# A two-layer attention kernel: its beginning in chunks, and items, queries and minus the maxima of the first attention placed anew

**Profiler page.** One profiled execution on the slowest core, in us unless ns is written; L12 is line 12 of the kernel. 1 busy time (PEld: TensorE's weight loads), 2 busy tenths in 40 slices (PEclk: granted clock), 3 DMA queues, 4 the chain that ended last, 5 costly groups with the idle time before them and its releaser, 6 DMA issues.

```text
span 2245.2 us, 35828 instructions
## 1 busy us (share of the span) xinstructions
PE 2099.1 (93%) x12074; PEld 934.2 (42%) x12074; DVE 1741.8 (78%) x2794; ACT 1757.7 (78%) x2387; POOL 1226.4 (55%) x763
## 2 busy tenths in 40 slices
PE   5899999999999999999999999899999999999997
PEld 2444444444444444444444443333333333333334
DVE  5677777787787777777777775789999999999913
ACT  1588888888888888888888888268878888888882
POOL 1477777777777687687687688332113025006003
PEclk8799999999999999999999999679999999999998
DMA  3000000000000000000000000000000000000000
GB/s 119 1 1 1 1 1 1 1 1 1 1 1 1 1 1 1 1 1 1 1 1 1 1 20 1 1 1 1 2 1 1 2 1 6 2 2 6 1 1 10
DMA packets 12270, 11.30 MB, mean 5 GB/s; under 512 B 2112, under 2 KB 10944, under 8 KB 11968
## 3 DMA queue, kind: packets, MB, share of 16 engines
q1 hardware_dynamic: 12096, 9.01, 1.3%
HBM read 7.69 MB, written 1.05 MB: 4 GB/s over the span
## 4 chain that ended last, share of the span: by engine, by line
PE 61%; DVE 16%; ACT 13%; issue 6%; POOL 1%; DVEq 0%; ACTq 0%; POOLq 0%
PE acc_o L523 11%; PE acc_o L644 10%; PE scores L630 9%; PE scores L493 8%; ACT prob L830 6%; DVE mxp L1343 5%; PE ring L468 5%; DVE accp L1377 5%; ACT scores L838 3%; DVE mxp L1449 3%; ACT prob L861 2%; PE ring L689 2%; PE ring L610 2%; PE ring L697 2%; PE ring L542 2%
## 5 line engine op out<-in xcount | busy, mean ns | idle before, releaser
L1008 POOL TENSOR_TENSOR accp<-accp,prob 128x1024 f32<-128x1024 f32 x318 | 809.1, 2544 | 61.7 <-ACT prob L830 22.4
L1343 DVE TENSOR_REDUCE mxp<-ring 128x1 f32<-128x512 f32 x1024 | 648.1, 683 | 176.0 <-PE ring L468 166.3
L861 ACT ACTIVATE prob<-scores 128x512 f32<-128x512 f32 x1024 | 544.1, 599 | 136.0 <-PE scores L630 133.7
L830 ACT ACTIVATE prob<-scores 128x1024 f32<-128x1024 f32 x512 | 520.0, 1016 | 132.0 <-PE scores L493 109.5
L493 PE MATMUL scores<-q_all,k_all 64*128 64x512 f32 x3072 | 556.8, 408 | 6.4 <-ACT scores L838 4.9
L1449 DVE TENSOR_REDUCE mxp<-ring 128x1 f32<-128x512 f32 x789 | 510.1, 683 | 50.2 <-PE ring L610 34.2
L838 ACT ACTIVATE scores<-minus_all 128x1024 f32<-128x1024 f32 x510 | 524.5, 1029 | 26.3
L523 PE MATMUL acc_o<-prob,v 128*64 128x512 f32 x2048 | 497.4, 606 | 0.0
L468 PE MATMUL ring<-k_all,q_all 64*128 64x512 f32 x1024 | 412.3, 438 | 56.2 <-DVE q_all L1329 24.4
L493 PEld LDWEIGHTS scores<-q_all,k_all 64*128 64x128 f32 x3072 | 340.3, 186 | 64.1 <-ACT scores L838 26.1
L630 PE MATMUL scores<-q_all,k_all 32*128 32x512 f32 x1024 | 304.7, 494 | 13.0 <-ACT prob L861 8.8
(11 more groups left out here) (189 smaller groups left out, 1657.4 us busy)
## 6 DMA issues: line engine op xcount, KB each, us to landing
w_all<-w_pairs SPq DMA_DIRECT2D x1, 1344.0 KB, 11.1
pos_sb<-pos SPq DMA_DIRECT2D x1, 1024.0 KB, 5.8
w_sb<-w SPq DMA_DIRECT2D x4, 256.0 KB, 4.6
mrow<-m_rows SPq DMA_DIRECT2D x64, 2.0 KB
w_all<-w SPq DMA_DIRECT2D x1, 1024.0 KB, 5.4
q_all<-m_rows SPq DMA_DIRECT2D x64, 2.0 KB
out<-ff SPq DMA_DIRECT2D x4, 256.0 KB, 2.2
wout_sb<-wout_pairs SPq DMA_DIRECT2D x1, 512.0 KB, 7.6
```

The costliest lines, as they stand in the source:

```text
L830: nc.scalar.activation(prob[:, T % SLOTS1, :, :], sc[T % 2][:, :, :], ACT.Exp, scale=SCALE1).then_inc(exp_done, 1)
L861: nc.scalar.activation(prob2[:, h // 2, T % 2, h % 2, :], sc2[place % 3], ACT.Exp, scale=SCALE2).then_inc(exp2_done, 1)
L1008: nc.gpsimd.tensor_tensor(accp[:, k % 2], accp[:, k % 2], prob[:, T % SLOTS1], ALU.add).then_inc(pool_acc, 1)
L1343: done(nc.vector.reduce_max(mxp1[k % 2][:, h * QT + q, kc:kc + 1], bank[:], AX.X), ("max", k, q, kc, h))
```

**Timings so far.**

| what | before |
|---|---|
| time, median of 3 runs | 2246.72 us (2244.43 to 2246.75) |
| profiled execution: its own time, and its span | 2247.04 us, 2245.2 us |
| granted TensorE clock, mean | 0.974 |
| TensorE busy | 2099.1 us (93%) |
| VectorE busy | 1741.8 us (78%) |
| ScalarE busy | 1757.7 us (78%) |
| GpSimd busy | 1226.4 us (55%) |
| 700 to 745 us: TensorE, VectorE, ScalarE, GpSimd busy | 42.96, 33.40, 38.68, 29.25 us |
| 40 to 60 us: the same, and granted clock | 18.21, 13.92, 3.16, 4.00 us; 0.59 |

**Reference program.**

```python
# x: (1, 2048, 128) f32
def _L0_attn_ref(x, W_qkv, b_qkv, W_out, b_out):     # 16 heads of 64
    qkv = (x @ W_qkv + b_qkv).reshape(b, s, 3, 16, 64)
    q, k, v = (qkv[:, :, 0], qkv[:, :, 1], qkv[:, :, 2])
    k = k + pos_enc[None, :, None, :]
    scores = jnp.einsum('bqhd,bkhd->bhqk', q, k) / 8
    attn = jax.nn.softmax(scores, axis=-1)
    out = jnp.einsum('bhqk,bkhd->bqhd', attn, v).reshape(b, s, 1024)
    return out @ W_out + b_out

def _L0_ffn_ref(src, ...):                           # 16 heads of 8, then 4 experts
    ...
    attn = softmax(q k^T * 8 ** -0.5) v, then Wo + bo
    x = _layer_norm(src + attn, ln1_g, ln1_b)
    expert_idx = floor(x @ router_w + router_b) mod 4
    ff_out = relu(x @ W1[e] + b1[e]) @ W2[e] + b2[e], of the token's own expert
    return _layer_norm(x + ff_out, ln2_g, ln2_b)

x = x + _L0_attn_ref(_layernorm(x), ...)
x = x + _L0_ffn_ref(_layernorm(x), ...)
```

**Change tried.** In the beginning, x is loaded in four chunks with a semaphore each, and statistics, square roots, normalising, transposes and copies (now by ScalarE) go chunk by chunk; key projections stand between the first maxima products; two value projections and the bias rows move into chunk 0 of the loop; ten instead of eight products of chunk 1 are made early. In the loop, each step's item stands ahead of the products with the values, and VectorE does it ahead of its additions and reciprocals; several items change their step. VectorE rounds the queries from the bank itself and then forms the rest. Minus the maxima go from `m_rows` to a row in DRAM and from there by a broadcast DMA into all partitions of one of two `minus_all` buffers, in place of two matmuls and two ScalarE copies per chunk; the first two tiles still use `mrow`.

```diff
@@ -54,23 +53,23 @@
 COUPLES = [(q, kc) for kc in range(NC) for q in range(QT)]
-EARLY1 = 8
+EARLY1 = 10
 def last_item1(k, j):
     c = k % NC
-    if j == 1 and k > 0:
+    if k == 0 and j in (0, 2, 5):
+        return {0: ("V", 0, 2), 2: ("rows",), 5: ("V", 0, 3)}[j]
+    if j == 1 and k + 2 < CHUNKS1:
+        return ("Q", k + 2)
+    if j == (2 if k < LAST1 else 1) and k > 0:
         return ("sums", k - 1)
-    if j == 2 and k + 2 < CHUNKS1:
-        return ("Q", k + 2)
-    if j in (3, 6) and k // NC + 1 < PAIRS:
-        half = 0 if j == 3 else 1
+    if j in (4, 6) and k // NC + 1 < PAIRS:
+        half = 0 if j == 4 else 1
         return ("K", k // NC + 1, 2 * c + half) if c < 2 else ("V", k // NC + 1, 2 * (c - 2) + half)
-    if j == 4 and k + 1 < CHUNKS1:
+    if j == 3 and k + 1 < CHUNKS1:
         return ("fin", k + 1)
-    if j == 5 and k + 1 < CHUNKS1:
-        return ("minus", k + 1)
     if j == (7 if k < LAST1 else 4) and k > 0:
@@ -79,7 +78,7 @@
     if k < LAST1:
-        return [j - 2] if 2 <= j < 2 + QT else []
+        return {3: [0], 4: [1], 5: [2, 3]}.get(j, [])
     return {2: [0, 1], 3: [2, 3]}.get(j, [])
@@ -134,9 +133,17 @@
     early = [("couple", 1, *c) for c in COUPLES[:EARLY1]]
-    return ([("T", c) for c in range(NC)] + [("Q", 0), ("K", 0, 0), ("V", 0, 0), ("V", 0, 1), ("K", 0, 1)] + tiles[0]
-            + [("K", 0, 2)] + tiles[1] + [("K", 0, 3), ("V", 0, 2), ("V", 0, 3)] + tiles[2] + [("Q", 1)] + tiles[3]
-            + [("rows",)] + early[:3] + [("fin", 0)] + early[3:] + [("minus", 0)])
+    def between(c, *items):
+        return tiles[c][:2] + list(items[:1]) + tiles[c][2:3] + list(items[1:]) + tiles[c][3:]
+    return ([("T", 0), ("Q", 0), ("K", 0, 0), ("T", 1), ("K", 0, 1)] + between(0, ("T", 2), ("K", 0, 2))
+            + between(1, ("T", 3), ("K", 0, 3)) + between(2, ("V", 0, 0), ("V", 0, 1)) + between(3, ("Q", 1))
+            + [("fin", 0)] + early)
+def early_split():
+    return ("couple", 1, *COUPLES[QT])
...
@@ -278,8 +283,8 @@
         qhi, qlo = q_all[:, 0:NC, :], q_all[:, NC:2 * NC, :]
-        mrow = sb("mrow", [128, 2, CW], F32R)
-        minus_all = sb("minus_all", [128, 2, CW])
+        mrow = sb("mrow", [128, CW], F32R)
+        minus_all = sb("minus_all", [128, 2, 2, CW])
         onesw = sb("onesw", [128, 128], F32R)
...
@@ -401,6 +407,8 @@
+        m_dram = nc.dram_tensor("m_dram", [2, 2 * CW], F32, kind="Internal").ap()
         block = ctx.enter_context(nc.Block())
...
@@ -497,19 +506,11 @@
                     return
-                if t < 2:
-                    pe.wait_ge(m_dma, 32 * (k + 1))
+                if t == 0:
+                    pe.wait_ge(m_row, 16 * 2)
                 for h in range(2):
-                    nc.tensor.matmul(sc[u][:, h, :], onesw[half(h), :], mrow[half(h), k % 2, :],
+                    nc.tensor.matmul(sc[u][:, h, :], onesw[half(h), :], mrow[half(h), :],
                                      start=False, stop=True).then_inc(sc_ready[u], 1)
-            def minus(k):
-                pe.wait_ge(m_dma, 32 * (k + 1))
-                for h in range(2):
-                    bank = begin(("minus", k, h))
-                    end(nc.tensor.matmul(bank[:], onesw[half(h), :], mrow[half(h), k % 2, :], start=True, stop=True),
-                        ("minus", k, h))
...
@@ -733,16 +733,13 @@
-            pe.wait_ge(ld, 16 * LOADS1)
-            pe.wait_ge(tokens_ready, 1)
+            pe.wait_ge(ident_ld, 16)
             for it in start1():
+                if it[0] in ("Q", "K", "V"):
+                    wait_free(pe, ("T", it[-1]))
                 if it == ("Q", 0):
-                    for c in range(NC):
-                        wait_free(pe, ("T", c))
                     pe.wait_ge(pair0_dma, 16 * 2)
-                elif it == ("rows",):
-                    pe.wait_ge(pairs_dma, 16 * 3)
-                elif it == ("minus", 0):
+                elif it == early_split():
                     pe.wait_ge(blank, 4)
@@ -758,11 +755,11 @@
                             scores(T)
-                    values(NT * k + 2 * j)
-                    values(NT * k + 2 * j + 1).then_inc(pv_done, 1)
                     it = last_item1(k, j)
                     if it:
                         item1(it)
+                    values(NT * k + 2 * j)
+                    values(NT * k + 2 * j + 1).then_inc(pv_done, 1)
                     for it in LATE1.get((k, j), []):
@@ -796,21 +793,20 @@
         def _(act):
-            def deviation(n):
-                act.wait_ge(var_ready, n)
-                nc.scalar.activation(std[:], std[:], ACT.Sqrt).then_inc(std_ready, 1)
+            def deviations(c):
+                act.wait_ge(var_ready, c + 1)
+                cols = slice(c * QT, (c + 1) * QT)
+                nc.scalar.activation(std[:, cols], std[:, cols], ACT.Sqrt).then_inc(std_ready, 1)
+            def tokens1(c):
+                wait_full(act, ("T", c))
+                nc.scalar.activation(xnt[:, c * CW:(c + 1) * CW], ring[bank_of(("T", c))][:],
+                                     ACT.Copy).then_inc(free[bank_of(("T", c))], 1)
             def v_copy(p, b):
                 wait_full(act, ("V", p, b))
                 nc.scalar.activation(v1[:, p % 2, b * QT:(b + 1) * QT, :], ring[bank_of(("V", p, b))][:]
                                      .rearrange("p (t n) -> p t n", t=QT), ACT.Copy).then_inc(free[bank_of(("V", p, b))], 1)
-            def rounded_queries(k):
-                p, c = k // NC, k % NC
-                wait_full(act, ("Q", k))
-                nc.scalar.activation(qhi[:, c, :], ring[bank_of(("Q", k))][:], ACT.Identity,
-                                     bias=bqk_all[:, p, 0:1]).then_inc(qh_ready, 1)
@@ -832,18 +828,9 @@
                 if T % NT < 4:
-                    for h in range(2):
-                        wait_free(act, ("minus", T // NT, h))
+                    act.wait_ge(m_spread, 16 * (T // NT + 1))
                 act.wait_ge(exp_done, T - 1)
-                nc.scalar.activation(sc[T % 2][:, :, :], minus_all[:], ACT.Copy).then_inc(seeded, 1)
-            def minus_copy(k):
-                for h in range(2):
-                    wait_full(act, ("minus", k, h))
-                    if k > 0:
-                        act.wait_ge(seeded, NT * k - 2)
-                    nc.scalar.activation(minus_all[:, h, :], ring[bank_of(("minus", k, h))][:],
-                                         ACT.Copy).then_inc(free[bank_of(("minus", k, h))], 1)
+                nc.scalar.activation(sc[T % 2][:, :, :], minus_all[:, T // NT % 2], ACT.Copy).then_inc(seeded, 1)
@@ -921,16 +908,15 @@
-            deviation(1)
-            act.wait_ge(pair0_dma, 16 * 2)
+            for c in range(NC):
+                deviations(c)
             for it in start1():
                 if it[0] == "V":
                     v_copy(*it[1:])
-                elif it[0] == "Q":
-                    rounded_queries(it[1])
+                elif it[0] == "T":
+                    tokens1(it[1])
             exps(0)
             exps(1)
-            minus_copy(0)
             seed(2)
...
@@ -1165,8 +1147,8 @@
                         normalise(k - 1)
-                    if t == 8 and last_item1(k, 3) and last_item1(k, 3)[0] == "K":
-                        split_keys(*last_item1(k, 3)[1:])
+                    if t == 10 and last_item1(k, 4) and last_item1(k, 4)[0] == "K":
+                        split_keys(*last_item1(k, 4)[1:])
                     if t == 8 and k == CHUNKS1 - 2:
@@ -1219,12 +1201,13 @@
             x_t = x.rearrange("(t p) n -> p t n", p=128)
-            sp.dma_start(x1[:], x_t).then_inc(ld, 16)
-            sp.dma_start(ident[:], identity).then_inc(ld, 16)
+            for c in range(NC):
+                sp.dma_start(x1[:, c * QT:(c + 1) * QT, :], x_t[:, c * QT:(c + 1) * QT, :]).then_inc(x_ld[c], 16)
+            sp.dma_start(ident[:], identity).then_inc(ident_ld, 16)
             sp.dma_start(w_all[:, 0, :], w_pairs[0]).then_inc(pair0_dma, 16)
             sp.dma_start(bqk_all[:], bqk_pairs).then_inc(pair0_dma, 16)
-            sp.dma_start(pos_sb[:], pos).then_inc(ld, 16)
-            sp.dma_start(row_sb[:], b_out[None, :].to_broadcast([128, DM])).then_inc(ld, 16)
+            sp.dma_start(pos_sb[:], pos).then_inc(pos_ld, 16)
+            sp.dma_start(row_sb[:], b_out[None, :].to_broadcast([128, DM])).then_inc(pairs_dma, 16)
             sp.dma_start(wout_sb[:], wout_pairs.rearrange("a k n -> k a n")).then_inc(pairs_dma, 16)
@@ -1246,9 +1229,16 @@
                 wait_free(sp, ("fin", k))
-                for h in range(2):
-                    sp.dma_start(mrow[64 * h:64 * h + 1, k % 2, :].bitcast(F32),
-                                 m_rows[QT * h:QT * (h + 1), :].bitcast(F32)).then_inc(m_dma, 16)
+                if k == 0:
+                    for h in range(2):
+                        sp.dma_start(mrow[64 * h:64 * h + 1, :].bitcast(F32),
```

(94 more changed lines are left out.)

1 line of the change is left out of this document (removed).

**Outcome.** Faster: a run takes 2.6% less time than it did.

The changed kernel takes 2189.85 us (median of 4 runs, 2181.94 to 2193.95) against 2246.73 us: a ratio of 0.974, with a 95% interval of 0.9715 to 0.9765, so 57 us faster. The profiled execution has a span of 2192.2 us against 2245.2 us, 53.0 us less; with 2193.95 us it is the slowest of the four.

The account below looks back on a forecast made before the run. TensorE was taken to bound the first attention, busy 42 to 43 of every 45 us. Savings of 2.37 us a chunk (some 73 us over 31 chunks) and 14 us in the beginning: 2247 less 87 is 2160 us, range 2125 to 2200.

Parts of the forecast that it names:

- 0.50 us of matmuls: First attention: the two matmuls spreading minus the maxima, 12.0 us in all, 0.50 us a chunk, are replaced by the DMA broadcast.
- waiting for the bank that the copies held: First attention: TensorE's wait for the bank held by copies of minus the maxima, 13.9 us or 0.58 a chunk, goes away.
- the round trip stays off the path: First attention: the round trip through DRAM has more than two steps of some 5 us to land in.
- The beginning: Before and into the loop: about 5 us of load wait, 4 us of overlap, 4 to 5 us of moved rows; 14 us.
- the moving of rows and value projections: Beginning: rows moved into the loop were expected to give 4 to 5 us.
- The wait ahead of the sums: First attention: TensorE's wait for VectorE's last addition ahead of the sums, 11.5 us or 0.50 a chunk, goes away.
- The wait for the queries: First attention: TensorE's wait for queries ScalarE rounds and VectorE splits, 18.9 us in 24 chunks, 0.79 a chunk, goes away.
- VectorE stays below TensorE: First attention: VectorE takes over one pass of 0.7 us a chunk and still stays below TensorE.
- the step in which VectorE does both query passes and an addition: First attention: this step, ahead of the next maxima, could spoil part of the gain; no size given.
- That way to a slower kernel: First attention: GpSimd's late division and VectorE hold up products ahead of the values, 3 us a chunk, about 2265 us; slower: 0.04.

**Why the prediction was partly right.**

The forecast was 2160 us with a range of 2125 to 2200 us; the kernel took 2189.85 us, so the direction and the range held, and the gain was 57 us in place of 87. In the middle of the first attention a chunk became 1.74 us shorter, where the prediction added up 2.37 us. Put in one behind the other, the parts of the change gave 1.28 us (the DRAM row), 0.23 us (VectorE rounds the queries) and 0.44 us (the items' new steps), and took 0.21 us (the items ahead of the products with the values).

**The main cause.** Most of the gain is minus the maxima going through a row in DRAM and a broadcast DMA in place of two matmuls and two ScalarE copies per chunk. That part alone took the kernel before from 2247.81 to 2208.07 us, 39.7 of the 57 us, and its chunk from 41.52 to 40.24 us. Taken back out of the changed kernel, it lengthened the chunk by 1.09 us and gave 2224.62 us. The prediction had 1.08 us for it (0.50 us of matmuls, 0.58 us of waiting for the bank that the copies held), and was right that the round trip stays off the path: the broadcast landed in 3.6 us (median), and in the kernel with that part alone ScalarE waited for it once, for 0.2 us in 980.

**The beginning, right in size by luck.** The prediction put chunk-by-chunk loading, normalising and projecting, and the bias rows moved into the loop, at 14 us. The first chunk's output copy did come 15.0 us earlier, at 108.7 in place of 123.7 us. But with the DRAM row alone that copy came at 121.6 us; with the new beginning and VectorE's rounding added, at 112.7 us; with the items' new steps and ten early products, at 112.1 us; and the items ahead of the values made the rest, each by one profiled execution. So the beginning, with the rounding, gave about 9 us, and other parts filled the sum up. Nor was the moving of rows and value projections a gain of 4 to 5 us: the first exponential was 19.5 us earlier (58.15 in place of 77.66 us), but chunk 0, which now holds them, took 50.6 us from there to its copy in place of 46.0 us.

**The wait ahead of the sums, right.** TensorE's wait for VectorE's last addition, ahead of the sums, was put at 0.50 us a chunk. With the items behind the products with the values, setting them back to their old steps as well cost 0.44 us a chunk (40.01 against 39.57 us), and brought that wait back at 12.0 us in 24 chunks.

**The wait for the queries, the step that failed.** The prediction took the whole 0.79 us a chunk, in which TensorE stood for the queries' rounding and rest, as removed. With ScalarE rounding the queries again, the chunk was only 0.19 us longer (39.97 against 39.78 us). Seen from the other side, VectorE's rounding gave 0.23 us a chunk to a kernel with the DRAM row (40.24 to 40.01 us) and brought the wait for the queries only from 19.6 us in 25 chunks to 14.2 us in 24. The bank is still held through two passes of 0.75 us on VectorE; in place of ScalarE's pass of 0.67 us and VectorE's of 0.75 us that is hardly a shorter hold. The term of 0.79 us measured about 0.2 us: it was mis-sized by 0.6 us a chunk, or 18 us over 31 chunks.

**The items ahead of the values gave a chunk nothing.** The prediction had no term of its own for this. They did move TensorE's wait from the queries (14.8 us in 25 chunks with the items behind) to VectorE's maxima (14.8 us in 50). With them put back behind the values the chunk was 39.57 us, 0.21 us shorter, and the kernel took 2180.47 us.

**"VectorE stays below TensorE" was wrong where it counted.** Over the kernel it holds (VectorE is 82% busy), but not in steps 0 and 1, where it does two additions and the two query passes between the maxima without a pause; both times TensorE then found the ring of three banks full. The two additions took 2.82 and 1.95 us in place of 2.72 and 1.21 us before, because both now waited for an addition of GpSimd. With these two additions cut to 2 x 16 columns the chunk fell by 1.50 us, to 38.28 us, and TensorE was busy 976.5 of 980 us. So VectorE, and not TensorE's own work, set the length of these steps. That kernel does less work than the prediction's, so 1.50 us is not the size of the miss; 0.63 us a chunk is (2.37 less 1.74). The prediction had named the step in which VectorE does both query passes and an addition as what could spoil part of the gain, and gave it no number.

**The clock and the ends.** In the profiled execution, the slowest of four, TensorE ran for 24 us at the lower of its two levels (1.2 GHz) late in the second attention, which the change doesn't touch; that part took 685.7 in place of 675.4 us. With the items behind the values it took 675.5 us. Three other variants had 6.8 us at that level there, and took 678.0 to 678.3 us. What made the clock fall isn't known. Of the 1.74 us a chunk in the middle (54 us over 31 chunks) 49.0 us were left. The last four chunks of the first attention took 172.2 us in both kernels (by the starts of its output copies); with the items put back behind the values they took 167.8 us.

**Two numbers of the prediction don't fit.** It put the length of a chunk at 40.8 us (980 us over 24), where it measured 41.52 us; the waits per chunk were divided by their own counts and stand. And a hold of 3 us in each of 31 chunks, on top of 2160 us, makes 2253 us, not the 2265 us that it named for its slower kernel.

That way to a slower kernel, in which GpSimd's division and VectorE hold up the products placed ahead of the values, didn't come about: in the list of waits of 980 us TensorE's products waited for nothing but 14.8 us of VectorE's maxima.

**What to carry to other kernels.**

A row that must stand on all partitions, and is known early enough, can be spread by a DMA from DRAM instead of TensorE and a copy. Here there were 6.1 us from the row's writing to the first instruction that needed the spread copy in the kernel with that part alone, and 12.5 us in the changed one (medians, worked out from the starts in the traces), and the 6.1 us were enough. What it took off the busiest engine was gained in full. A wait that the profile names isn't gained by moving the work that it names to another engine: ask who holds the bank, and for how long, in the new order. Count the slack of a helper engine per step, over as many steps as the buffers between it and the busiest engine can cover, and not per chunk; and take its instructions' durations from the steps in which they wait for another engine.

**What the runs showed of the hardware.**

VectorE's 128x1024 addition took 1.21 us in steps in which it began with no instruction of GpSimd running, and 2.82 and 1.95 us in steps 0 and 1, where one was. All 62 additions over 1.5 us in the changed kernel ended 1.1 us behind an instruction of GpSimd that ran when they began. A 128x32 addition took 1.78 us in one place and 0.77 us in another, both times ending 0.05 us behind GpSimd's addition, and 0.18 us at its shortest. The Trainium skill's page "SBUF — State Buffer", section "SBUF: two separate sides", says that a VectorE instruction with two SBUF inputs and a GpSimd one that reads SBUF exclude each other on a shared pair of ports for the whole instruction. These rows agree with that: the additions read two SBUF tensors, and the maxima, which read PSUM, kept their 683 and 681 ns in both kernels.

The DMA broadcast put 512 KB into SBUF 32 times, in 3.6 us each (median), while the four compute engines were busy, and the instructions compared didn't get longer by it: with the row alone, ScalarE's fills took 1028 ns against 1029 ns before, the exponentials 1015 ns against 1016, and VectorE's maxima 682 ns against 683. The same section of the Trainium skill's page "SBUF — State Buffer" says that the engine and DMA sides of SBUF don't contend, and the trace agrees.

The busy time of a group is that of its union: the two matmuls that spread minus the maxima counted 0.50 us a chunk in the kernel before, where they ran side by side, and 0.96 us with them put back into the changed kernel, where they ran one behind the other, at 496 and 480 ns each. Taking 0.50 us as their price came out near the measured 1.28 us only with the wait of 0.58 us that stood beside it.
